# A four-layer cross-attention kernel on eight cores: one-hot rows on ScalarE, stack loads ahead of the mask row, last output projections by token halves, a new grid

## Chip, cores and metric

One Trainium2 chip, 8 cores, each with its own copy of the program. Every core computes two of the 16 batch entries; nothing is exchanged between cores. The metric is the device time in microseconds of the slowest core.

## What is computed

Four layers follow one another on x (16 x 256 x 512, f32), all attending to the same ctx (16 x 256 x 512):

```python
# L0: channels as sequence, 16 heads of 16 channels, 512 keys; mean and std of the attended values
attn = softmax(mask(q * scale @ k)); mean = attn @ v; ex2 = attn @ (v * v)
x = (instance_norm(x) * sqrt(relu(ex2 - mean * mean)) + mean) * mask
# L1: keys and values from layer_norm(ctx), 16 heads of 32
x = x + tanh(gate) * (softmax(mask(Q @ K.T * scale)) @ V @ Wo.T)
# L2: queries from layer_norm(x); then a feed-forward part of inner width 2048
x = x + attention(layer_norm(x), ctx) @ cproj_w + cproj_b
x = x + gelu(layer_norm(x) @ fc_w + fc_b) @ proj_w + proj_b
# L3: 32 query heads of 16 on 8 key heads, additive mask per token pair
x = layer_norm(attention(x, ctx) @ Wo + bo + x) * gamma + beta
```

Queries, keys, scores and sums are kept at full f32 accuracy: each f32 operand is split into a high part (rounded to fp32r) and a low part (the rest), and a product is three matmuls.

## The kernel before

**Units.** A core works through ten units: L0 for two batches and two channel halves (units 0 to 3), L1 (4, 5), L2 (6, 7), the feed-forward part for both batches together, then L3 (8, 9). A unit's attention runs in steps of four tiles: "S" are scores of 128 queries against all keys (do_scores, L587), whose negated row maxima VectorE (DVE) takes (do_max, L1038, or L1028 with a mask); "R" turns the maxima into rows of the query stack (L607, copied by ScalarE (ACT) at L862); "T" are the transposed scores with the maximum subtracted by the product itself (L628), whose exponential ACT takes (L842); "A" multiplies the probabilities by ones and by the values (L656); "N u o 0/1/2" are the two reciprocals by token halves (do_recip, L1047) and the normalise (do_normalise, L1065) of a group, with the split into high and low.

**Stacks.** The key stack and the query stack hold three copies of 32 rows (high and low parts), a row of the mask (partition 96) and, from partition 97, one-hot rows in the key stack that pick the query's maximum. The projections "J u K" and "J u Q" go from PSUM through ACT (high and raw, do_split, L889 and L897), GpSimd (POOL) or, late in the kernel, DVE (low, L1306 or L1107), a store to DRAM ("bounce", L1477) and 3, 6 or 12 loads into the stack ("stack u K", do_stack, L1499 and L1513). "mask u" is a DMA load of a byte row, a DVE instruction, and a DMA into the stack row (L1569); for units 0 and 1 SyncE (SP) first waits for all four one-hot rows (L1555). In L0 the normalised moments are gathered by eight DMAs (do_gather, L1523); then follow "var" and "y" on POOL and "root" on ACT, which end in L1's input.

**Order.** Nothing is scheduled at run time. PLAN gives each unit a start and offsets for its S, T, R, A and N, EVENTS a time for every other piece; make_script sorts all by time, and each engine, and SP and ACT as DMA queues, runs its pieces in that order, with semaphores between engines. The times are only sort keys. "P u job" and "J u job" are the first and the second half of a projection (do_job) with other work between; "warm" are matmuls without use (L811); "WL" and "WS" load a weight (L923) and split a piece of it (L942 high, L1399 low); "XT", "CT" and "FT" are transposes of inputs (L713); "FL n m" and "FS n m" load and split chunk m of fc_w (n = 0) and proj_w (n = 1) in a ring of three (L1579, L1582, L964, L1287). FL of chunk m waits until fc or proj m - 3 is done. "ln_stats" and "ln_apply" are the layer norms, "bias" and "bias_ff" additions by POOL (L1442, L1448), "mk" the splitting of L3's mask.

**What the change touches.** do_onehot (L1230) is DVE's. SP's order at the start is: store K, store Q, mask 0, stack 0 K, stack 0 Q, ctx_load 1, x 1. POOL sets the query stack to one with three memsets (L1374, L1379, L1380). The O jobs of units 7 and 9 are one piece each (12 matmuls), while those of units 4, 5, 6 (L1, L2) are in two halves; the last group of units 7 and 9 has its low part on DVE (L1071) instead of POOL. The output result goes to x at L1117 or L1120; the last layer norm is L1154 to L1168.

## Time and profile before

| | us |
|---|---|
| median of 3 runs | 669.76 (668.16 to 669.78) |
| profiled execution | 666.74 |
| its slowest core, first to last instruction | 664.9 |
| its cores | 658.6 to 664.9, mean granted clock 0.950 to 0.957 |
| PE busy | 604.4 (91%) |
| DVE busy | 408.7 (61%) |
| ACT busy | 329.2 (50%) |
| POOL busy | 241.7 (36%) |

| stretch of the span | PE busy | what runs |
|---|---|---|
| 0 to 50 us | 27.1 | loads, first projections, first scores |
| 50 to 250 | 195.1 | units 0 to 4 |
| 250 to 300 | 43.7 | end of unit 4, projections of units 5 and 6 |
| 300 to 400 | 91.4 | units 5 to 7 |
| 400 to 520 | 115.7 | end of unit 7, feed-forward from 426 to 516 |
| 520 to 640 | 114.4 | units 8 and 9 |
| 640 to 664.9 | 17.0 | last groups, output projection, layer norm, store |

All rows are of core 6, the slowest. Busy time is that of instructions; the clock column of a window is the granted TensorE clock, 1.00 for 2.4 GHz and 0.50 for 1.2 GHz. In a timeline a row gives start, duration, engine, line, operation, tiles with shape, how many instructions were merged, and in brackets the idle time before with what ended it.

### The profile page before, as it was taken

To read this page: it belongs to the slowest core of one execution; us is meant where nothing else is said; L and a number is where in the kernel's file an instruction comes from. 1 tells how busy PE (TensorE), PEld (TensorE's weight loads), DVE (VectorE), ACT (ScalarE), POOL (GpSimd) and SP (SyncE) were. 2 spreads that over 40 slices of the span, in tenths; PEclk is the share of its full clock that TensorE was granted. 3 is DMA by queue.
4 is the path that set the end of the run, shared out by engine and by line. 5 is a ranking of instruction groups with operands and counts; after the bars stand their busy time and mean duration, and the time that the engine had idled before them with its cause. 6 is when DMAs were issued, how large, how long until landed. Compare 5 with 4: busy or idle time off the path is not lost.

```text
span 664.9 us, 11894 instructions; the slowest of 8 cores (658.6 to 664.9 us)
## 1 busy us (share of the span) xinstructions
PE 604.4 (91%) x4665; PEld 455.1 (68%) x4665; DVE 408.7 (61%) x799; ACT 329.2 (50%) x591; POOL 241.7 (36%) x213
## 2 busy tenths in 40 slices
PE   7359999999999988988998798999999979999995
PEld 5327656566678676777876575778887867778773
DVE  4846687778776365344464877485253375766775
ACT  2106568567876568356537355443243324453440
POOL 5801064425352236966314825282332210102011
PEclk9558999999999999888999899899999969999999
DMA  5342845417223617871955650263430442400001
GB/s 122 101 121 68 171 124 99 92 42 200 64 73 97 161 40 205 219 237 63 250 142 169 175 139 0 59 180 95 118 98 32 126 97 65 127 1 1 2 22 43
DMA packets 50712, 70.50 MB, mean 106 GB/s; under 512 B 6764, under 2 KB 21696, under 8 KB 50656
## 3 DMA queue, kind: packets, MB, share of 16 engines
q1 hardware_dynamic: 43504, 57.94, 33.5%
q10 hardware_dynamic: 7152, 11.80, 6.6%
q8 instruction: 37, 0.61, 0.4%
q14 instruction: 19, 0.16, 0.1%
HBM read 51.22 MB, written 16.25 MB: 101 GB/s over the span
## 4 chain that ended last, share of the span: by engine, by line
PE 73%; DVE 7%; ACT 6%; POOL 5%; issue 4%; DMA 3%; SPq 2%; ACTq 0%; DVEq 0%
PE jobs L266 17%; PE attended L656 17%; PE scores_t L628 10%; PE scores L587 9%; PE scores_t L266 5%; PE scores_t L623 5%; PE scores L266 3%; PE attended L266 3%; ACT probs L842 3%; DVE reciprocals L1047 2%; DMA weights_a_raw<-w_wq 1%; PE scores_t L607 1%; DVE key_stack L1230 1%; DVE minus_max L1038 1%; DMA query_stack<-bounce 1%
## 5 line engine op out<-in xcount | busy, mean ns | idle before, releaser
L842 ACT ACTIVATE probs<-scores_t 128x512 f32<-128x512 f32 x256 | 147.7, 599 | 113.0 <-PE scores_t L628 108.4
L1038 DVE TENSOR_REDUCE minus_max<-scores 128x1 fp32r<-128x512 f32 (+1 forms) x192 | 126.1, 679 | 72.1 <-PE scores L587 71.6
L587 PE MATMUL scores<-key_stack,query_stack 97*128 97x256 f32 (+1 forms) x384 | 113.1, 356 | 26.1 <-DMA query_stack<-bounce 15.6
L628 PEld LDWEIGHTS scores_t<-query_stack,key_stack 101*128 101x128 f32 (+1 forms) x512 | 89.5, 193 | 41.3 <-ACT probs L842 15.7
L628 PE MATMUL scores_t<-query_stack,key_stack 101*128 101x256 f32 (+1 forms) x512 | 110.3, 301 | 5.4 <-ACT probs L842 4.1
L1047 DVE RECIPROCAL reciprocals<-attended 128x128 f32<-128x128 f32 x80 | 73.5, 939 | 54.4 <-PE attended L656 54.4
L587 PEld LDWEIGHTS scores<-key_stack,query_stack 97*128 97x128 f32 x384 | 67.4, 201 | 45.1 <-issue 24.0
L656 PE MATMUL attended<-probs,ones 128*32 128x256 f32 x1024 | 69.4, 389 | 2.3 <-ACT probs L842 2.0
L656 PE MATMUL attended<-probs,values 128*32 128x256 f32 x1024 | 67.9, 382 | 0.0
L1028 DVE CUSTOM_DVE_ANT_0 scores<-scores,mask_clamped 128x256 f32<-128x256 f32 x128 | 51.7, 448 | 21.9 <-PE scores L587 20.7
L862 ACT ACTIVATE query_stack<-scores_t 5x512 fp32r<-5x512 f32 (+2 forms) x48 | 35.2, 734 | 56.3 <-PE scores_t L607 55.5
L1306 POOL TENSOR_TENSOR natural<-natural 128x512 fp32r<-128x512 f32 (+1 forms) x25 | 32.2, 1290 | 74.7 <-ACT natural L897 62.6
L1287 DVE TENSOR_TENSOR ff_chunk<-ff_chunk_raw,ff_chunk 128x512 fp32r<-128x512 f32 x32 | 38.0, 1208 | 19.9 <-ACT ff_chunk L964 19.2
L1392 POOL TENSOR_TENSOR attended_split<-attended_split_raw,attended_split 128x256 fp32r<-128x256 f32 x22 | 17.0, 775 | 86.8 <-DVE attended_split L1067 86.8
L266 PE MATMUL scores_t<-ff_x_split,ff_chunk 128*128 128x512 f32 x192 | 45.5, 389 | 0.0
L656 PEld LDWEIGHTS attended<-probs,values 128*32 128x32 f32 x1024 | 29.5, 109 | 21.7 <-issue 3.2
L623 PE MATMUL scores_t<-key_stack,ident_r 128*128 128x512 f32 x128 | 43.4, 421 | 0.6
L656 PEld LDWEIGHTS attended<-probs,ones 128*32 128x32 f32 x1024 | 26.9, 110 | 24.2 <-ACT probs L842 4.9
L266 PEld LDWEIGHTS scores_t<-ff_x_split,ff_chunk 128*128 128x128 f32 x192 | 36.0, 188 | 7.5
L266 PE MATMUL jobs<-x_split,weights_a 128*128 128x256 f32 (+1 forms) x216 | 35.3, 315 | 5.6 <-POOL x_split L1306 3.2
L1463 POOL TENSOR_TENSOR ff_hidden_split<-ff_hidden_split_raw,ff_hidden_split 128x512 fp32r<-128x512 f32 x16 | 22.0, 1378 | 44.6 <-DVE ff_hidden_split L1292 44.5
L266 PEld LDWEIGHTS jobs<-x_split,weights_a 128*128 128x128 f32 x216 | 30.4, 203 | 9.9 <-issue 5.4
(184 smaller groups left out, 970.6 us busy)
## 6 DMA issues: line engine op xcount, KB each, us to landing
bounce<-natural SPq DMA_DIRECT2D x28, 512.0 KB, 3.7
query_stack<-bounce SPq DMA_DIRECT2D x48, 256.0 KB, 5.5
key_stack<-bounce SPq DMA_DIRECT2D x24, 256.0 KB, 4.8
ff_chunk_raw<-w_fc SPq DMA_DIRECT2D x16, 256.0 KB, 3.2
ff_chunk_raw<-w_proj SPq DMA_DIRECT2D x16, 256.0 KB, 2.8
key_stack<-bounce SPq DMA_DIRECT2D x24, 128.0 KB, 4.4
ctx_raw<-ctx SPq DMA_DIRECT2D x4, 512.0 KB, 6.4
weights_b_raw<-w_wk ACTq DMA_DIRECT2D x2, 1024.0 KB, 9.2
```

What stands on the lines that cost most here:

```text
L266: last = pe.matmul(out, lhs(k, a), rhs(k, b), start=start and k == 0 and n == 0, stop=stop and k == depth - 1 and n == 2)
L587: last = pe.matmul(SB[:, n % 2, i * layer.keys:(i + 1) * layer.keys], stack_q(u, ROW1 + 1, qt, q0 + i * P, P), keys, start=True, stop=True)
L623: pe.matmul(bank, IDR[:, :], mask_split(par)[:, h].rearrange("p k n -> p (k n)"), start=h == HI, stop=False)
L628: last = pe.matmul(bank[:, kk * TOK:(kk + 1) * TOK], KS[0:layer.depth, par, blk, (k % 2) * P:(k % 2 + 1) * P], stack_q(u, layer.depth, qt, ...
L656: last = pe.matmul(OB[32 * c:32 * c + 32, g % 2, part * TOK:(part + 1) * TOK], lhs, PR[:, steps[u, s] % 2, c, kk * TOK:(kk + 1) * TOK], st ...
L842: act.activation(PR[:, steps[u, s] % 2, j, :], AB[:, v % 2, :], ACT.Exp, scale=layer.scale).then_inc(act_done, 1)
L862: act.activation(dst, src, ACT.Copy).then_inc(act_done, 1)
L1028: last = dve.tensor_tensor_reduce(out=o, in0=o, in1=mask_clamped(u % 2)[:, 0, i, :], scale=-1.0, scalar=3.0e38, op0=ALU.add, op1=ALU.min, ...
L1038: dve.tensor_reduce(dst, src, AX.X, ALU.max, negate=True).then_inc(maxima_done, 1)
L1047: dve.reciprocal(RC[:, cols], OB[:, g % 2, cols]).then_inc(recip_done, 1)
L1287: dve.tensor_tensor(w[:, LO, n, :], raw[:, LO, n, :], f32(w[:, HI, n, :]), ALU.subtract).then_inc(ff_lo[n], 1)
L1306: pool.tensor_tensor(d(LO), d(RAW), f32(d(HI)), ALU.subtract).then_inc(lo_done, 1)
```

## The change

1. The eight one-hot copies move from DVE (tensor_copy) to ACT (activation Copy).
2. At the start SP issues the stack of K ahead of the mask row; the load of the mask bytes comes behind the stores of K and Q; the store of J 1 Q comes ahead of the next ctx load. J 1 Q moves ahead of the first scores on PE.
3. The ones of the query stack are set in four memsets of eight slots: one ahead of all, "ones 1" behind the zeros of unit 1's key stack, "ones 2" and "ones 3" (slots 8 to 15, which units 4 and 5 are the first to use) later; units 4 and 5 wait for them.
4. The O jobs of units 7 and 9 get a "P" part. All two-part O jobs are now cut at three groups of four instead of two. In units 7 and 9 the last group is normalised and split by token halves on DVE (do_normalise_half): half 0 behind the first reciprocal, half 1 behind the second. O0 needs half 0 only; O1 waits for half 1 (a_half). J 9 K0 comes between J 7 O0 and P 7 O1.
5. All sort keys are new, so the order within each engine differs in many places. Those that the prediction speaks of: J 5 XT1's low part on POOL ahead of WS k2; WS v2 and J 5 Q1 behind split_ctx 6 and the last WS k2; WL q2 ahead of P 6 K0; mask 5 ahead of unit 3's last gather on SP, A 3 7 1 behind J 5 CT1; bp and bo3 ahead of FL 0 3; bias_ff behind gelu 5 (it was behind gelu 0); fc 3 ahead of proj 0 0; FL 0 7 behind FL 1 6; mk 9 on DVE behind S 8 2 2 (it was ahead of J 9 Q0); ff_out 1 behind J 8 Q0; warm 3 (12 matmuls) behind J 9 Q0; stack 9 K0 and mask 9 behind all chunk loads.

```diff
@@ PLAN @@
-    0: dict(at=0, lead=10.24, rows=1.09, attend=[5.34, 6.93], normal=[2.92, 6.22, 7.33]),
+    0: dict(at=0, lead=10.2, rows=1.11, attend=[5.66, 7.15], normal=[3.64, 6.98, 9.37]),
...
@@ EVENTS @@
...
+    (-72.059, "WS", "w0", 1), (-71.341, "consts", 0), (-63.022, "norm_mask", 0), (-59.1, "onehot", 0, 0), (-52.928, "onehot", 0, 1),
+    (-52.35, "split_ctx", 0), (-50.716, "WS", "w0", 0), (-49.667, "onehot", 0, 2), (-49.142, "split_x", 0), (-48.249, "J", 0, "K"),
+    (-47.872, "WS", "w0", 2), (-47.853, "J", 0, "Q"), (-47.649, "onehot", 0, 3), (-44.537, "stacks", 1), (-44.514, "onehot", 1, 0),
+    (-44.263, "ones", 1), (-43.238, "onehot", 1, 1), (-42.484, "onehot", 1, 2), (-35.911, "mask_load", 0), (-35.466, "stack", 0, "K"),
+    (-33.514, "mask", 0), (-31.676, "stack", 0, "Q"), (-29.673, "warm", 0, 1, "start"), (-28.129, "onehot", 1, 3), (-16.431, "norm0", 0),
...
@@ -343,7 +345,7 @@
     first_group_after_ff = min(n for op, n in groups.items() if op[0] > FF_AFTER)
 
     low_on_dve = {key for key, n in splits.items() if n >= splits[9, "K0"]}
-    attended_on_dve = {(u, UNITS[u][0].groups - 1) for u in (FF_AFTER, len(UNITS) - 1)}
+    attended_by_half = {(u, UNITS[u][0].groups - 1): n for n, u in enumerate((FF_AFTER, len(UNITS) - 1))}
 
 
     pl = Places(nc)
@@ -475,7 +477,7 @@
 
     ident_steps, ident_done, onehot_done = sem("ident_steps"), sem("ident_done"), sem("onehot_done")
     stack_zeroed, stack_ones, identr_done, consts_set = (
-        sem("stack_zeroed"), [sem("stack_ones0"), sem("stack_ones1")], sem("identr_done"), sem("consts_set"))
+        sem("stack_zeroed"), sem("stack_ones"), sem("identr_done"), sem("consts_set"))
     const_in = [sem("const0_in"), sem("const1_in")]
     bv2_in, bp_in, bo3_in, gb_in = sem("bv2_in"), sem("bp_in"), sem("bo3_in"), sem("gb_in")
     in_x, in_c, in_q, in_m, in_mk = [sem("in_x0"), sem("in_x1")], sem("in_c"), sem("in_q"), sem("in_m"), [sem("in_mk0"), sem("in_mk1")]
@@ -486,7 +488,8 @@
     scores_ready, maxima_done = sem("scores_ready"), sem("maxima_done")
     act_ready, act_done = sem("act_ready"), sem("act_done")
     av_done, recip_done, norm_done = sem("av_done"), sem("recip_done"), sem("norm_done")
-    a_hi, a_lo = sem("a_hi"), sem("a_lo")
+    a_hi, a_lo, a_half, half_raw, half_high = (
+        sem("a_hi"), sem("a_lo"), sem("a_half"), sem("half_raw"), sem("half_high"))
     job_ready, bank_free, lo_done = sem("job_ready"), [sem("bank_free0"), sem("bank_free1")], sem("lo_done")
     nat_stored = [sem(f"nat_stored{n}") for n in range(NAT_SLOTS)]
     nat_moved = {(name, par): sem(f"moved_{name}_{par}") for name in ("K", "Q", "K0", "K1", "Q0", "Q1") for par in range(2)}
@@ -702,8 +705,9 @@
                         pe.wait_ge(ident_done, 2)
                 bank = FB[:, k % 2, :]
                 n = int(job[-1]) if job[-1].isdigit() else 0
+                cut = 3 if job[0] == "O" else 2
                 of4, of2 = ((range(4), range(2)) if part is None else
-                            (range(2 * part, 2 * part + 2), range(part, part + 1)))
+                            ((range(cut), range(cut, 4))[part], range(part, part + 1)))
                 if job[1:2] == "T":
                     src = (norm_source(u)[0] if job[0] == "C" else
                            XN[:, nat_slot[f"f{b}" if job[0] == "F" else u]] if job[0] == "F" or name == 2 else X[:, b])
@@ -746,6 +750,8 @@
                     for g in of4:
                         if n == 0:
                             pe.wait_ge(a_lo, attended[u, g] + 1)
+                        elif (u, g) in attended_by_half:
+                            pe.wait_ge(a_half, attended_by_half[u, g] + 1)
                         last = exact_product(pe, bank, lambda _, h: AS[:, h, g, n * P:(n + 1) * P],
                                              lambda _, h: weight_part(key, h)[:, g, :], 1, start=g == 0, stop=g == 3)
                 if part != 0:
@@ -788,10 +794,12 @@
                     return
                 pe.wait_ge(m_moved[u % 2], mask_moves(u))
                 if u < 2:
-                    pe.wait_ge(stack_ones[u], 1)
+                    pe.wait_ge(stack_ones, u + 1)
                     pe.wait_ge(onehot_done, 4 * u + 4)
                     pe.wait_ge(consts_set, 1)
                     pe.wait_ge(identr_done, 1)
+                if u in (4, 5):
+                    pe.wait_ge(stack_ones, u - 1)
                 if name == 3:
                     pe.wait_ge(mk_lo, u - 7)
 
@@ -975,6 +983,14 @@
                 if m == HT - 1:
                     act.activation(ST8[:, 9:10], ST8[:, 8:9], ACT.Exp, scale=0.0)
 
+            def do_onehot(par, r):
+
+                if par == 0 and r == 0:
+                    act.wait_ge(ident_done, 2)
+                dst = KS[ROW1:L0.depth, par, :, :].rearrange("p (a r f) n -> p a r (f n)", a=2, r=4)[:, :, r, :]
+                src = OHF[ROW1:L0.depth, r:r + 1].unsqueeze(2).to_broadcast([L0.depth - ROW1, 2, 2 * TOK])
+                act.activation(dst, src, ACT.Copy).then_inc(onehot_done, 1)
+
             for op in script:
                 if op[0] == "T":
                     do_exp(*op[1:])
@@ -991,6 +1007,8 @@
                     do_weight_load(op[1])
                 elif op[0] == "WS":
                     do_weight_high(*op[1:])
+                elif op[0] == "onehot":
+                    do_onehot(*op[1:])
                 elif op[0] == "norm_sum":
                     do_norm_sum(*op[1:])
                 elif op[0] == "root":
@@ -1065,11 +1083,19 @@
                 dve.tensor_tensor(AS_RAW[:, LO, o, :], OB[:, g % 2, TOK:2 * TOK], RC[:, :], ALU.mult).then_inc(norm_done, 1)
                 dve.wait_ge(norm_done, g + 1)
                 dve.tensor_copy(AS[:, HI, o, :], AS_RAW[:, LO, o, :]).then_inc(a_hi, 1)
-                if (u, o) in attended_on_dve:
-                    dve.wait_ge(a_lo, attended[u, o])
-                    dve.wait_ge(a_hi, attended[u, o] + 1)
-                    dve.tensor_tensor(AS[:, LO, o, :], AS_RAW[:, LO, o, :], f32(AS[:, HI, o, :]),
-                                      ALU.subtract).then_inc(a_lo, 1)
+
+            def do_normalise_half(u, o, half):
+
+                g, n, cols = groups[u, o], attended_by_half[u, o], slice(half * P, (half + 1) * P)
+                raw, high, low = AS_RAW[:, LO, o, cols], AS[:, HI, o, cols], AS[:, LO, o, cols]
+                dve.wait_ge(recip_done, 2 * g + 1 + half)
+                dve.tensor_tensor(raw, OB[:, g % 2, TOK + half * P:TOK + (half + 1) * P], RC[:, cols],
+                                  ALU.mult).then_inc(half_raw if half == 0 else norm_done, 1)
+                dve.wait_ge(*((half_raw, n + 1) if half == 0 else (norm_done, g + 1)))
+                dve.tensor_copy(high, raw).then_inc(half_high if half == 0 else a_hi, 1)
+                dve.wait_ge(*((half_high, n + 1) if half == 0 else (a_hi, attended[u, o] + 1)))
+                dve.wait_ge(a_lo, attended[u, o] + half)
+                dve.tensor_tensor(low, raw, f32(high), ALU.subtract).then_inc(a_half if half else a_lo, 1)
 
             def do_value(u, job):
 
@@ -1223,19 +1249,18 @@
                     dve.wait_ge(c_hi, 1)
                     dve.tensor_tensor(CS[:, LO], CTX[:, :], f32(CS[:, HI]), ALU.subtract).then_inc(c_lo, 1)
 
-            def do_onehot(par, r):
-
-                dst = KS[ROW1:L0.depth, par, :, :].rearrange("p (a r f) n -> p a r (f n)", a=2, r=4)[:, :, r, :]
-                src = OHF[ROW1:L0.depth, r:r + 1].unsqueeze(2).to_broadcast([L0.depth - ROW1, 2, 2 * TOK])
-                dve.tensor_copy(dst, src).then_inc(onehot_done, 1)
-
             dve.wait_ge(ident_done, 2)
             dve.tensor_copy(IDR[:, :], IDF[:, :]).then_inc(identr_done, 1)
             for op in script:
                 if op[0] == "S":
                     do_max(*op[1:])
                 elif op[0] == "N":
-                    do_normalise(*op[1:3]) if op[3] == 2 else do_recip(*op[1:])
+                    if op[3] and op[1:3] in attended_by_half:
+                        do_normalise_half(op[1], op[2], op[3] - 1)
+                    elif op[3] == 2:
+                        do_normalise(*op[1:3])
+                    if op[3] < 2:
+                        do_recip(*op[1:])
                 elif op[0] == "J":
                     job, name = op[2], UNITS[op[1]][0].name
                     if op[1:] in low_on_dve:
@@ -1259,8 +1284,6 @@
                     dve.wait_ge(w_hi, n + 1)
                     dve.tensor_tensor(WA[:, LO, part], WA_RAW[:, LO, part], f32(WA[:, HI, part]),
                                       ALU.subtract).then_inc(w0_lo, 1)
-                elif op[0] == "onehot":
-                    do_onehot(*op[1:])
                 elif op[0] == "mask":
                     do_mask(op[1])
                 elif op[0] == "norm0" and op[1] % 2 == 0:
@@ -1371,13 +1394,13 @@
             pool.memset(ONES3[:, 16:32], 1.0)
             pool.memset(ONES3[:, 32:48], 0.0).then_inc(consts_set, 1)
             pool.memset(f32(KS[0:ROW1, 0, :, :]), 0.0).then_inc(stack_zeroed, 1)
-            pool.memset(f32(QS[:, 0, 0:8, :]), 1.0).then_inc(stack_ones[0], 1)
+            pool.memset(f32(QS[:, 0, 0:8, :]), 1.0).then_inc(stack_ones, 1)
             for op in script:
-                if op[0] == "stacks":
-                    if op[1] == 1:
-                        pool.memset(f32(KS[0:ROW1, 1, :, :]), 0.0).then_inc(stack_zeroed, 1)
-                        pool.memset(f32(QS[:, 0, 8:16, :]), 1.0)
-                        pool.memset(f32(QS[:, 1, :, :]), 1.0).then_inc(stack_ones[1], 1)
+                if op[0] == "stacks" and op[1] == 1:
+                    pool.memset(f32(KS[0:ROW1, 1, :, :]), 0.0).then_inc(stack_zeroed, 1)
+                elif op[0] == "ones":
+                    par, first = ((1, 0), (0, 8), (1, 8))[op[1] - 1]
+                    pool.memset(f32(QS[:, par, first:first + 8, :]), 1.0).then_inc(stack_ones, 1)
                 elif op[0] == "J":
                     u, job = op[1:]
                     if (u, job) in splits and (u, job) not in low_on_dve:
@@ -1386,7 +1409,7 @@
                         pool.wait_ge(*job_freed(u, job))
                         v = V[:, u % 2, :].rearrange("p (a c) -> p a c", c=32)
                         pool.tensor_tensor(v[:, :, 16:32], v[:, :, 0:16], v[:, :, 0:16], ALU.mult).then_inc(v_ready, 1)
-                elif op[0] == "N" and op[3] == 2 and op[1:3] in attended and op[1:3] not in attended_on_dve:
+                elif op[0] == "N" and op[3] == 2 and op[1:3] in attended and op[1:3] not in attended_by_half:
                     pool.wait_ge(a_hi, attended[op[1:3]] + 1)
                     o = op[2]
                     pool.tensor_tensor(AS[:, LO, o, :], AS_RAW[:, LO, o, :], f32(AS[:, HI, o, :]), ALU.subtract).then_inc(a_lo, 1)
@@ -1485,7 +1508,9 @@
                 if u >= 2:
                     sp.wait_ge(act_ready, last_t[u - 2] + 1)
                 if u < 2:
-                    sp.wait_ge(*((stack_zeroed, u + 1) if job == "K" else (stack_ones[u], 1)))
+                    sp.wait_ge(*((stack_zeroed, u + 1) if job == "K" else (stack_ones, u + 1)))
+                if u in (4, 5) and job == "Q1":
+                    sp.wait_ge(stack_ones, u - 1)
                 if job[0] == "K" and name == 3:
                     sp.wait_ge(zeroed, 3 * (u - 7))
                 sp.wait_ge(nat_stored[slot], stored_before[u, job] + 16)
```

## Rows read from the trace of the kernel before

**Rows 1.** Page, its first line.
```profile
span 664.9 us, 11894 instructions; the slowest of 8 cores (658.6 to 664.9 us)
```

**Rows 2.** Chain in order of time, 0 to 62 us: start, duration, what.
```profile
1.25 9.62 DMA weights_a_raw<-w_wq
...
19.17 8.63 DVE key_stack L1230
...
32.44 7.67 DMA query_stack<-bounce
...
52.25 2.56 PE jobs L266 x6
```

**Rows 3.** Timelines of DVE, POOL and SP's queue, 0 to 62 us.
```profile
14.15 2.98 DVE L1230 CAST key_stack<-onehot 5x1024 fp32r<-5x1024 f32 x3
...
23.73 3.50 POOL L1380 MEMSET query_stack<- 128x4096 f32 x1
...
16.60 2.39 SPq L1477 DMA_DIRECT2D bounce<-natural  x2
...
31.55 1.32 SPq L1513 DMA_DIRECT2D query_stack<-bounce  x3
```

**Rows 4.** Timelines of POOL and ACT, 258 to 310 us.
```profile
262.64 2.51 POOL L1399 TENSOR_TENSOR weights_b<-weights_b_raw,weights_b 128x512 fp32r<-128x512 f32 x2
...
276.95 1.75 POOL L1399 TENSOR_TENSOR weights_c<-weights_c_raw,weights_c 128x512 fp32r<-128x512 f32 x1
...
298.71 1.68 ACT L942 ACTIVATE weights_a<-weights_a_raw 128x512 fp32r<-128x512 f32 x3 [1.73 <-DMA weights_a_raw<-w_wq]
300.41 1.02 ACT L862 ACTIVATE query_stack<-scores_t 5x1024 fp32r<-5x1024 f32 x1
```

**Rows 5.** DMA issues, 0 to 62 us: KB each, median us to landing.
```profile
bounce<-natural SPq DMA_DIRECT2D x4, 512.0 KB, 3.2
...
query_stack<-bounce SPq DMA_DIRECT2D x3, 256.0 KB, 6.2
```

**Rows 6.** Windows: length, busy PE, PEld, DVE, ACT, POOL, clock, DMA share, GB/s.
```profile
47.70:55.70 8.00, 8.00 (x25) 6.41 (x24) 4.49 (x8) 3.83 (x7) 0.00 (x0) 0.50 0.01 2
```

**Rows 7.** Timeline of PE, 262 to 310 us, the four waits.
```profile
266.43 2.26 PE L266 MATMUL jobs<-x_split,weights_a 128*128 128x256 f32 x12 [2.85 <-POOL x_split L1306]
283.61 0.36 PE L266 MATMUL jobs<-ctx_split_high,weights_b 128*128 128x256 f32 x1 [1.79 <-issue]
...
295.42 0.72 PE L266 MATMUL jobs<-weights_c,ctx_split_high 128*128 128x512 f32 x2 [1.15 <-POOL weights_c L1399]
304.53 2.63 PE L266 MATMUL jobs<-x_split,weights_a 128*128 128x256 f32 x12 [1.67 <-issue]
```

**Rows 8.** Timelines of PE and DVE, 402 to 446 us.
```profile
421.49 4.78 PE L811 MATMUL scores<-ident_r 128*128 128x512 f32 x14
...
433.00 8.59 DVE L1287 TENSOR_TENSOR ff_chunk<-ff_chunk_raw,ff_chunk 128x512 fp32r<-128x512 f32 x5
```

**Rows 9.** Page, part 6: KB each, median us from issue to landing.
```profile
ff_chunk_raw<-w_fc SPq DMA_DIRECT2D x16, 256.0 KB, 3.2
```

**Rows 10.** Timelines of DVE, POOL and PE, 520 to 550 us.
```profile
526.73 0.69 DVE L1107 TENSOR_TENSOR x_split<-x_split_raw,x_split 128x512 fp32r<-128x512 f32 x1 [1.48 <-ACT x_split_raw L889]
...
532.31 2.73 DVE L1107 TENSOR_TENSOR natural<-natural 128x512 fp32r<-128x512 f32 x1 [3.83 <-ACT natural L897]
...
529.82 4.68 POOL L1442 TENSOR_TENSOR x<-x,out_bias 128x1024 f32<-128x1024 f32 x2
...
535.89 1.56 PE L587 MATMUL scores<-key_stack,query_stack 97*128 97x256 f32 x4 [2.83 <-DVE minus_max L1028]
```

**Rows 11.** Windows, the stretch with the half clock behind 533 us.
```profile
533.50:543.80 10.30, 7.62 (x27) 6.42 (x28) 8.12 (x33) 1.45 (x3) 1.00 (x1) 0.50 0.55 122
```

**Rows 12.** Timelines of DVE and PE, 636 to 665 us.
```profile
651.82 1.77 DVE L1047 RECIPROCAL reciprocals<-attended 128x128 f32<-128x128 f32 x2 [4.64 <-PE attended L656]
...
654.96 3.70 PE L266 MATMUL jobs<-weights_b,attended_split 128*128 128x512 f32 x15 [0.91 <-DVE attended_split L1071]
```

39 lines of the change are left out of this document (19 added, 20 removed), and 136 rows, old and new, of the table EVENTS.

## Prediction

> **What bounds the kernel now.** I read the page first: TensorE (PE) is busy 91% (the table above) of a span of 664.9 us [rows 1], so time is to be had only where PE waits, or where it runs at the half clock. The stretches of 10 us show where that is: the first 50 us, four places between 262 and 305 us, the passage from the feed-forward to the last layer (530 to 544), and the last 12 us. Between them PE is 90 to 100% busy at full clock, and no edit to another engine can gain there.
>
> The chain of waits for the start is in order of time: after the first projections it stands on one VectorE (DVE) cast into key_stack, the fourth one-hot row, 8.63 us, and later on the landing of the last query-stack DMA, 7.67 us [rows 2]. The timeline tells why the cast was long: the first three took 2.98 us together, and the slow one lies beside three GpSimd (POOL) memsets of which the last ends at 27.2 [rows 3]. The SyncE (SP) queue is in program order, and "mask 0" waits for all four one-hot rows, so the nine stack DMAs behind it were issued from 28.8 to 32.9 only.
>
> **The change, part by part.**
>
> *One-hot rows on ScalarE (ACT), stack before mask.* Eight ACT copies 5x1024 come in. The nearest row is an ACT copy of just that form, 1.02 us [rows 4]; eight are 8.2 us, all before the first softmax, where ACT has little else to do. Two lie ahead of the split of the query weights, whose data land at 1.25 + 9.62 = 10.9 [rows 2]; ACT is free for them from 8.8, so they end at 10.8, covered. At twice the price, x's split would be 2 us late. On DVE 8 casts go (some 13 us in the start), hidden from now on.
>
> New order on SP: store K, store Q, load mask, K stack, mask row, Q stack. The stores still go at 16.6 and end at 19.0 [rows 3]; K's takes 3.2 us to land [rows 5], so the K stack goes at 19.8. Six issues of 0.47 end at 22.6, the mask row (0.8) at 23.4, and the third Q issue starts at 24.4. Its landing takes 6.2 (median) to 7.7 [rows 2, 5], and perhaps 1 less, as the 1 MB of ctx and x now comes later. First scores: 29.6 to 32.1, taken 31.1 against 40.2: **9.1 us** (8.1 to 10.6). What could be late next is the mask byte row, now loaded behind both stores; it needs some 2.5 us and has 3.
>
> *J 1 Q ahead of the first scores.* It cost PE 2.56 us in the stream, at half clock (the stretch to 55.7 shows 0.50) [rows 2, 6]. It now lies in PE's idle 9 us. The work that moves up would have run at full clock later, so half is gained: **1.3** (1.3 to 2.6). Its store on SP now precedes ctx_load 1; it is ready near 30 and only those loads are queued behind, 50 us ahead of need.
>
> *Memsets of the query stack in three steps.* POOL's first 8.8 us become 5.3; the two others (1.8 us each) land in gaps of POOL of 3 to 23 us. Cost 0.
>
> *New grid, unit 5 to 6.* PE waits four times, 2.85 + 1.79 + 1.15 + 1.67 = 7.5 us [rows 7]. The first is for the second x_split low. POOL did it behind two weight pieces, 2.51 us [rows 4]; these now come behind it, but J 5 XT1 itself stands behind J 5 V1's second half: P 5 Q0 starts 2.4 to 2.9 earlier. The second: WS v2 and J 5 Q1 (1.75 + 1.29 [rows 4]) move behind the ctx split and the last k2 piece, which gives 3 us; but the o1 weights land when they did, so P 4 O0 now waits for their last low piece, some 2 us. The third stays at 1 us. The fourth hung on q2's load, issued after J 6 K0 and awaited until 298.7 [rows 4]; it now waits only for J 4 O1, 5 us sooner. Following the POOL queue through, P 6 K0 comes 2.3 earlier and P 6 Q0 2.6 with some scores already done. **2.6** (0 to 3.5). Against it: "mask 5" now precedes the gather of unit 3 on SP, and PE does A 3 7 1 some 2.3 us later. var 3 is then 2.8 late; root 3 had stood 2.8 behind J 5 K1, so this is just covered.
>
> *Unit 7's output projection.* DVE normalises token half 0 first; P 7 O0 takes three groups, J 7 O0 one. J 9 K0 now lies between O0 and O1. The layer norm ends 0.6 earlier and the 14 warm matmuls, 4.78 us [rows 8], start as much sooner; fc 0 stood right behind them. **0.8** (0 to 1.6).
>
> *Feed-forward.* 384 matmuls back to back; nothing to gain but one wait of 0.7. fc 3 now follows fc 2 directly. FL 0 3 is issued when fc 0 ends, lands 3.2 later [rows 9], and its split takes 1.5: 4.7 against the 5.4 of fc 1 and fc 2, cover 0.7. FL 0 7 stands behind FL 1 6 on SP: ready 1.3 before use. Cost **0** (0 to 3).
>
> *Into the last layer.* J 9 Q0's low part took DVE 2.73 us against 0.69 undisturbed, beside POOL's 4.68 us of biases; S 8 0 2 waited 2.83 for it, and PE had idled before [rows 10]. The clock then stood at 0.50 for 10.3 us with PE busy 7.6 [rows 11]. Now mk 9 comes behind S 8 2 2 on DVE; the biases, queued behind mk 9 on POOL, follow it out of the way. ff_out 1 lies behind J 8 Q0 low, so J 9 XT0 is 1 us late, but 12 of the warm matmuls move behind J 9 Q0 and fill the wait for the stack. Stall: 2.0. Clock: from 0 to 3.8 (half of 7.6); DVE needs 0.82 per maximum there, so I take 1.3. **3.3** (1 to 5.8).
>
> *Last output projection.* After attention DVE ran two reciprocals (1.77), the normalise, and PE then 15 matmuls in 3.7 [rows 12]. By halves, J 9 O0 starts 1.5 earlier, O1's first nine matmuls run beside half 1, and the end is bound by DVE: x, stats, centre, twice. Worked through: **1.0** (0.5 to 1.3). The halves add two small DVE instructions, inside that number.
>
> *New waits elsewhere* from an order changed everywhere: no row can show them. The trace's own small PE waits at unit borders are 0.3 to 1.4 us; I take **2** lost (0 to 8).
>
> Sum: 9.1 + 1.3 + 2.6 + 0.8 + 3.3 + 1.0 - 2 = **16.1 us**. The profiled execution took 666.7 for a span of 664.9; it would be 650.6. The median of the runs is 669.8, 3.0 above it, so I predict 669.8 - 16.1 = **653.7**.
>
> The long cast beside a memset agrees with the Trainium skill's page "SBUF — State Buffer", section "Who interferes with whom": VectorE in a two-port mode and GpSimd exclude each other for a whole instruction, and ScalarE waits for nobody. The same section says that a VectorE operation with two SBUF inputs is held by a GpSimd one that reads SBUF; it speaks against the place that the feed-forward bias gets, the third rival.
>
> **The rivals.**
>
> 1. *The middle gives back.* The gather behind mask 5, or another crossing of queues, leaves only the start: 10.4 gained, and y 3 3 us late. 669.8 - 7.4 = 662.4. For it: root 3's cover is equal to the delay. Against: POOL's queue there gets shorter. 12%.
> 2. *The start is bound by something else*, so that the cast's end does not bring the stacks: the mask byte, or nine DMAs that land as slowly as before. Half of 9.1 is lost: 658.3. Against: in the rows PE, ACT and DVE have nothing due then. 8%.
> 3. *The bias beside the chunk splits.* bias_ff moves from behind gelu 0 to behind gelu 5. In its old place five chunk subtractions took 8.59, 1.7 each instead of 0.69 [rows 8]. Beside FS 0 7, FS 1 7 and FS 0 8 it adds 3.1, less 1.3 cover, and the old 0.7 wait goes: about 1 us, 655. 8%, as the rows show such lengthening twice; inside the range. (As a rule it is in the Trainium skill, "SBUF — State Buffer", "Who interferes with whom".)
> 4. *Chunk loads starve PE: slower.* SP now holds FL 0 m behind FL 1 m-1 of a later matmul. Were each of 13 reloads late by one proj half, 1.36 us, it would cost 17.7, more than the 16.1: 671.4. It decides once a chunk takes over 4.5 us to be ready instead of 3.2. 4%.
> 5. *All ends good*: 10.6 + 2.6 + 3.5 + 1.6 + 5.8 + 1.3 = 25.4: 644.4; with half of the excess 649. 10%.
>
> **How the numbers follow.** Forecast 58%, the rivals 12, 8, 8, 4 and 10. The range leaves out the slower case, half of the first rival and the best ends: 646 to 662. A change under 0.3% (2 us) can't be told from none. Faster by more: 0.94 (all but rival 4 and a corner of rival 1); within: 0.02; slower: 0.04.
>
> **What would show it.** First scores near 31 us, and no DVE one-hot; ACT copies of about 1 us. P 5 Q0's wait for x_split under 1 us. No 2.7 us subtraction before the first maxima of unit 8, and a shorter stretch at 0.50 there. From the last attention matmul to the end about 12 us instead of 13. The forecast is wrong if the first scores come after 34, or if fc and proj matmuls show waits on chunk loads.

## The result and the profile after

The kernel after takes 649.56 us (median of 4, 648.9 to 650.52), the kernel before 668.96 beside it (667.61 to 669.78): ratio 0.971 [0.968, 0.974], 19.4 us less where 16.1 were predicted, and inside the range of 646 to 662. The profiled execution took 648.9 us, with cores from 642.4 to 647.1 (before 658.6 to 664.9 [rows 1]). For w1, w2, w3 and v2, the last four kernels of the experiments, only cores with a mean granted clock of 0.95 or more are read (w1 and w2: 0 to 3, w3: 2 to 5, v2: 4 and 5) and no ratio is given, as some cores of most of their executions, and of the kernel before beside them, showed 0.93 or less and were slower.

The page of the kernel after, its first lines:

```profile
span 647.1 us, 11903 instructions; the slowest of 8 cores (642.4 to 647.1 us)
...
PE 603.9 (93%) x4665; PEld 453.9 (70%) x4665; DVE 392.9 (61%) x797; ACT 337.6 (52%) x599; POOL 238.9 (37%) x214
```

PE does the same work (603.9 us busy, 604.4 before) in a shorter span: nothing became cheaper on it, it waits less. Chain of waits for the start, after, in order of time (start, duration, what):

```profile
19.09 2.48 DMA mask_bytes<-mask_row
...
24.14 0.77 SPq L1594
...
25.91 5.11 DMA query_stack<-bounce
```

The 8.63 us cast of [rows 2] is gone from it. Timeline of the same stretch (start, duration, engine, line, operation):

```profile
17.31 4.83 ACT L992 ACTIVATE key_stack<-onehot 5x1024 fp32r<-5x1024 f32 x5
...
21.60 2.52 DVE L1208 TENSOR_SCALAR mask_row<-mask_bytes 1x512 fp32r<-1x512 uint8 x1 [4.08 <-DMA mask_bytes<-mask_row]
22.04 1.80 POOL L1403 MEMSET query_stack<- 128x2048 f32 x1
22.66 2.87 PE L268 MATMUL jobs<-x_split,weights_a 128*128 128x512 f32 x6
...
31.11 1.19 PE L590 MATMUL scores<-key_stack,query_stack 97*128 97x512 f32 x2 [5.58 <-DMA query_stack<-bounce]
```

An ACT copy takes 0.97 (4.83 for five), although POOL's memset of the key stack (18.58 to 22.09) runs beside most of them. J 1 Q stands at 22.66 in PE's idle time. The mask row of DVE, one partition wide, now takes 2.52 where it took 0.42 in the kernel before, clear of any memset:

```profile
17.05 0.42 DVE L1182 TENSOR_SCALAR mask_row<-mask_bytes 1x512 fp32r<-1x512 uint8 x1
```

To find the rest I put the start of each job's first matmul of all eight cores side by side. Medians in us; "gained" is the step's own:

| up to | before | after | gained | predicted |
|---|---|---|---|---|
| first scores, S 0 0 0 | 40.0 | 30.6 | 9.3 | 9.1 |
| T 0 1 1 (J 1 Q passed) | 56.5 | 45.6 | 1.6 | 1.3 |
| T 4 3 0 (units 0 to 4) | 259.2 | 248.4 | -0.1 | "elsewhere" |
| T 6 2 0 (unit 5 to 6) | 350.3 | 337.7 | 1.7 | 2.6 |
| T 7 3 3 | 401.6 | 388.6 | 0.5 | "elsewhere" |
| fc 0 (entry) | 422.9 | 409.9 | -0.1 | 0.8 |
| proj 15 1 (feed-forward) | 512.3 | 497.1 | 2.2 | 0 |
| T 8 0 0 (into the last layer) | 537.9 | 520.0 | 2.7 | 3.3 |
| A 9 7 1 | 648.9 | 631.0 | 0.0 | "elsewhere" |
| last matmul | 656.5 | 637.4 | 1.2 | 1.0 |

Sum 19.1 (19.0 from the rounded steps), of which "elsewhere" is +0.4; it was predicted at -2. A single row is good to some 0.5 us: the median of each core's own stretch gives 1.4 in the row of J 1 Q, 1.3 for unit 5 to 6, 1.8 for the feed-forward and -0.7 in the row of A 9 7 1, and the other rows within 0.2.

Unit 5 to 6, timeline after, against the four waits of [rows 7]:

```profile
254.95 4.56 PE L268 MATMUL jobs<-x_split,weights_a 128*128 128x256 f32 x36
...
264.54 1.31 POOL L1422 TENSOR_TENSOR weights_d_low<-weights_d_raw,weights_d_high 128x512 fp32r<-128x512 f32 x1
...
265.91 0.50 PE L268 MATMUL jobs<-weights_d_high,attended_split 128*128 128x512 f32 x1 [2.90 <-POOL weights_d_low L1422]
```

The first wait, 2.85 for x_split, is gone, and so are the second and the fourth; the third is 1.22. P 4 O0 waits 2.90 for o1's last low piece instead (I had put it at some 2).

Into the last layer, timeline and one window after, against [rows 10, 11]:

```profile
508.12 0.66 PE L717 MATMUL jobs<-ident,x 128*128 128x128 f32 x4 [0.78 <-DVE x L1321]
...
514.71 2.91 PE L819 MATMUL scores_t<-ident_r 128*128 128x512 f32 x12
...
516.58 0.69 DVE L1133 TENSOR_TENSOR natural<-natural 128x512 fp32r<-128x512 f32 x1 [4.89 <-ACT natural L905]
...
519.04 0.50 PE L590 MATMUL scores<-key_stack,query_stack 97*128 97x256 f32 x2 [0.95 <-DVE minus_max L1046]
```
```profile
522.90:526.30 3.40, 3.40 (x13) 3.02 (x13) 1.90 (x10) 0.93 (x2) 0.00 (x0) 0.50 0.00 0
```

J 9 Q0's low part takes 0.69 instead of 2.73, S 8 0 2 waits 0.95 instead of 2.83, and the half clock lasts 3.4 us instead of 10.3. J 9 XT0's wait of 0.78 for ff_out 1 is the small loss that was forecast.

The tail, timeline after, against [rows 12]:

```profile
634.60 5.79 PE L268 MATMUL jobs<-weights_b,attended_split 128*128 128x512 f32 x24
634.74 0.96 DVE L1065 RECIPROCAL reciprocals<-attended 128x128 f32<-128x128 f32 x1 [4.12 <-PE attended L659]
```

PE no longer stops inside the projection. From the first reciprocal to the end of the span are 12.4 us (647.1 - 634.7), before 13.1 (664.9 - 651.8). By the median core the last matmul comes 1.2 us sooner behind A 9 7 1 and the end of the span 0.9, as the work behind the last matmul takes 0.3 longer.

### The profile page after: what moved, and what is told of

Same layout as the page of the kernel before. It is cut to its first block, busy times and chain, and to the rows that moved or that the text cites. A ratio compares the mean times of both kernels' runs of the same rounds, so it can differ in the third digit from the quotient of the medians.

```text
span 647.1 us, 11903 instructions; the slowest of 8 cores (642.4 to 647.1 us)
## 1 busy us (share of the span) xinstructions
PE 603.9 (93%) x4665; PEld 453.9 (70%) x4665; DVE 392.9 (61%) x797; ACT 337.6 (52%) x599; POOL 238.9 (37%) x214
## 4 chain that ended last, share of the span: by engine, by line
PE 76%; ACT 7%; DVE 5%; POOL 4%; DMA 3%; issue 3%; SPq 2%; DVEq 0%; ACTq 0%; POOLq 0%
PE jobs L268 17%; PE attended L659 17%; PE scores_t L631 10%; PE scores L590 8%; PE scores_t L268 7%; PE scores_t L626 6%; PE scores L268 3%; PE attended L268 3%; ACT probs L850 3%; DMA value_bias<-w_bv 2%; PE scores_t L610 1%; SPq L1548 1%; PE jobs L717 1%; DVE minus_max L1056 1%; POOL natural L1329 1%
## 5 line engine op out<-in xcount | busy, mean ns | idle before, releaser
L590 PE MATMUL scores<-key_stack,query_stack 97*128 97x256 f32 (+1 forms) x384 | 111.3, 349 | 9.3 <-DMA query_stack<-bounce 5.6
L631 PEld LDWEIGHTS scores_t<-query_stack,key_stack 101*128 101x128 f32 (+1 forms) x512 | 88.4, 194 | 41.2 <-ACT probs L850 15.5
L631 PE MATMUL scores_t<-query_stack,key_stack 101*128 101x256 f32 (+1 forms) x512 | 112.0, 304 | 3.6 <-ACT probs L850 2.5
L1329 POOL TENSOR_TENSOR natural<-natural 128x512 fp32r<-128x512 f32 (+1 forms) x25 | 31.7, 1267 | 64.2 <-ACT natural L905 44.0
L1310 DVE TENSOR_TENSOR ff_chunk<-ff_chunk_raw,ff_chunk 128x512 fp32r<-128x512 f32 x32 | 31.3, 993 | 30.5 <-ACT ff_chunk L972 30.1
L972 ACT ACTIVATE ff_chunk<-ff_chunk_raw 128x512 fp32r<-128x512 f32 x32 | 19.8, 630 | 38.2 <-DMA ff_chunk_raw<-w_proj 26.9
L1486 POOL TENSOR_TENSOR ff_hidden_split<-ff_hidden_split_raw,ff_hidden_split 128x512 fp32r<-128x512 f32 x16 | 21.4, 1338 | 45.4 <-DVE ff_hidden_split L1315 45.4
```

Source lines behind the costliest of these rows:

```text
L590: last = pe.matmul(SB[:, n % 2, i * layer.keys:(i + 1) * layer.keys], stack_q(u, ROW1 + 1, qt, q0 + i * P, P), keys, start=True, stop=True)
L631: last = pe.matmul(bank[:, kk * TOK:(kk + 1) * TOK], KS[0:layer.depth, par, blk, (k % 2) * P:(k % 2 + 1) * P], stack_q(u, layer.depth, qt, ...
L1310: dve.tensor_tensor(w[:, LO, n, :], raw[:, LO, n, :], f32(w[:, HI, n, :]), ALU.subtract).then_inc(ff_lo[n], 1)
L1329: pool.tensor_tensor(d(LO), d(RAW), f32(d(HI)), ALU.subtract).then_inc(lo_done, 1)
```

## Experiments

There are twelve kernels, each with one question. "First scores" and other starts are medians of the cores as in the table; profile rows are of the slowest core unless another is named.

### What the start's 9 us hang on: four kernels made from the one before

```diff
 s1_act: do_onehot to ACT, the last two ahead of norm_sum 0 1
-                dve.tensor_copy(dst, src).then_inc(onehot_done, 1)
+                act.activation(dst, src, ACT.Copy).then_inc(onehot_done, 1)
 s2_order: K stack ahead of mask row 0
-    (-33.379, "mask", 0)
+    (-33.2, "mask", 0)
 s3_both: both of these
 s4_memset: POOL's memsets behind its part of J 0 V
-    (-23.093, "stacks", 1)
+    (-10, "stacks", 1)
```

> The kernel before with one edit: the eight one-hot casts are ACT copies (those of unit 1 ahead of norm_sum 0 1). SP's order stays: mask row 0 ahead of the K stack. My theory: what held the start was the 8.63 us cast beside POOL's memsets, and on ACT it takes about 1.0. The stores end at 19.0, the mask row is issued there, six K issues follow to 22.7, the third Q issue starts near 24.1: first scores at 31.5 (30 to 32.5) against 40.2, and the whole time about 9 less, 660. Rival 'order': the gain came from the K stack ahead of the mask row; then this kernel's first scores stay above 36. Rival 'landing': nine DMAs issued earlier land as much later, first scores above 35.

> The kernel before with one edit: on SP the K stack goes ahead of mask row 0; the one-hot casts stay on DVE. My theory: the mask row still waits for the 8.63 us cast (27.8), only the six K issues (2.8 us) leave the path behind it: Q stack issued by 30, first scores near 37.2 (36 to 38.5), time about 3 less than before, 666. Rival 'order': first scores near 31, time 660.

> The kernel before with both edits, one-hot copies on ACT and the K stack ahead of mask row 0. My theory: the edits do not add up; with the cast gone the order is worth nothing but the time in which the mask row is not ready: first scores 31 to 31.5 as in the kernel after (31.1), time 660 (9 less than before). If order and cast were worth their sum, it would be 3 us below the kernel with ACT copies alone.

> The kernel before with one edit: POOL's three memsets of 'stacks 1' come behind its part of J 0 V instead of beside the one-hot casts. My theory (a DVE cast is held for the length of a POOL memset): the fourth cast takes about 1.0 us instead of 8.63, with DVE still doing it; first scores near 31.5; the casts of unit 1 or other DVE work beside the later memsets (some 30 to 39) get longer instead. Rival 'the cast itself': it stays near 8 us because of the 5-partition broadcast source or its place, and first scores stay at 40.

| kernel | first scores | last matmul | ratio to before |
|---|---|---|---|
| before | 40.0 | 656.5 | 1 |
| s1_act | 34.1 | 651.7 | 0.992 [0.989, 0.995] |
| s2_order | 35.5 | 652.0 | 0.992 [0.990, 0.995] |
| s3_both | 31.9 | 647.5 | 0.989 [0.985, 0.993] |
| s4_memset | 31.9 | 648.5 | 0.992 [0.989, 0.995] |
| after | 30.6 | 637.4 | 0.971 [0.968, 0.974] |

Timeline of s4_memset:

```profile
19.55 1.29 DVE L1230 CAST key_stack<-onehot 5x1024 fp32r<-5x1024 f32 x2
...
27.25 3.50 POOL L1378 MEMSET key_stack<- 96x4096 f32 x1
...
32.68 1.19 PE L587 MATMUL scores<-key_stack,query_stack 97*128 97x512 f32 x2 [7.92 <-issue]
```

With DVE still doing the casts and SP's old order, moving one item of POOL (its three memsets) makes two casts take 1.29 us (0.65 each, against 8.63), and the first scores come 8.1 us sooner. That is the cause, shown by itself: the cast was held by the memsets. The engine that copies matters only because ACT is not held: in s1_act it takes 1.04 a copy. But then the next DVE instruction beside the memsets is the victim. Timelines of s1_act and of s2_order:

```profile
21.14 2.00 ACT L984 ACTIVATE key_stack<-onehot 5x1024 fp32r<-5x1024 f32 x2
21.76 6.07 DVE L1272 CAST query_mask<-query_mask_bytes 128x512 f32<-128x512 uint8 x1
22.28 0.76 SPq L1571 DMA_DIRECT2D key_stack<-mask_row  x1
```
```profile
19.19 9.21 DVE L1230 CAST key_stack<-onehot 5x1024 fp32r<-5x1024 f32 x2
...
27.88 0.76 SPq L1569 DMA_DIRECT2D key_stack<-mask_row  x1
...
35.35 1.19 PE L587 MATMUL scores<-key_stack,query_stack 97*128 97x512 f32 x2 [10.97 <-DMA query_stack<-bounce]
```

In s1_act the query mask's cast took 6.07 (0.43 elsewhere), and the first scores did not wait for it. My 31.5 for this kernel was 2.6 too early: in ACT's order the fourth copy stands behind WS w0 2 and starts at 21.14, so the mask row went at 22.28 and not at 19.0. Here the order on SP pays: s3_both gains another 2.2. s2_order alone gained 4.5 where I had 3; the cast still took 9 us, but the six K DMAs were out of the way and the last query stack landed some 5 us after its issue (7.67 before). The edits do not add up, 5.9 + 4.5 against 8.1, as expected; that the order would still be worth 2.2 once the cast is gone was not.

By the median core the start's gain is still there at the last matmul in s3_both (8.1 and 9.0), s4_memset (8.1 and 8.0) and s2_order (4.5 and 4.5), and 1.1 of it is lost in s1_act (5.9 and 4.8). The whole time goes by the slowest core and fell less: the ratio of s4_memset, 0.992, is some 5.6 us. The traces show where that went. With the feed-forward order of the kernel before, the stretch from fc 0 to proj 15 1 takes 88.5 to 94.9 us from core to core in these five kernels, behind a wait of 0.7 to 4.4 us at proj 1 0, or of 1.7 at proj 0 0; the slowest core of s4_memset is one with 94.5. In the kernel after every core takes 87.1 or 87.2. So of the change's 19.1 us by the median core, 9 are in the start.

### J 1 Q in the idle time

```diff
-    (-11.741, "J", 1, "Q")
+    (2.9, "J", 1, "Q")
```

> The kernel after with one edit: J 1 Q goes back from PE's idle time ahead of the first scores to its old neighbourhood, before T 0 0 3 (and its store on SP behind ctx_load 1). My theory: those 6 matmuls cost 2.5 us in the stream at the half clock; the lead over the kernel before at T 0 1 1 falls from 11.2 to about 9.1, first scores unchanged (31 +- 1), the whole time 1.3 to 2.1 more than the kernel after: 651.4. Rival (DVE's maxima set the pace of this stage, so PE has room for it): no loss, 649.6.

Ratio 0.976 [0.972, 0.980]. From the first scores to T 0 1 1 it takes 16.4 us against 14.9 in the kernel after: 1.5 lost (0.9 by each core's own stretch), where the theory had 2.1. The whole is 3.2 later at the last matmul: 1.5 is this, 1.0 a later start (31.7 against 30.6, where the cores of the two kernels spread over 3.6 and 2.5), which the edit may or may not cause, and 0.7 stays open.

### Projections by halves

```diff
-    (306.641, "P", 7, "O0"), (309.719, "P", 7, "O1"), (473.796, "P", 9, "O0"), (479.329, "P", 9, "O1")
-    (307.488, "J", 7, "O0"), (473.98, "J", 9, "O0")
+    (307.6, "J", 7, "O0"), (474.8, "J", 9, "O0")
-    attended_by_half = {(u, UNITS[u][0].groups - 1): n for n, u in enumerate((FF_AFTER, len(UNITS) - 1))}
+    attended_by_half = {}
+    (do_normalise does the low part of these groups again, as at L1071 of the kernel before)
```

> The kernel after with the output projections of units 7 and 9 undone: normalise by whole groups, no early part of three groups. My theory: end of the last attention to the end of the span grows by 1.0 (0.5 to 1.3), and the entry to the feed-forward (last attention matmul of unit 7 to fc 0) by 0.8: 1.8 in all, 651.4. Rival (the end is bound by the layer norm on DVE, the entry by the warm matmuls): under 0.5, 649.8.

Ratio 0.978 [0.974, 0.982]. T 7 3 3 to fc 0 took 23.0 us against 21.4, and A 9 7 1 to the last matmul 7.6 against 6.4: 1.6 and 1.2, together 2.8 where I had 1.8. (By each core's own stretch the entry is 22.5 against 21.4, with two cores at 24.0: 1.1 on six of the eight.) Timeline of this kernel at the entry to the feed-forward:

```profile
395.35 1.46 DVE L1090 TENSOR_TENSOR attended_split<-attended_split_raw,attended_split 128x256 fp32r<-128x256 f32 x1
...
396.86 0.50 PE L268 MATMUL jobs<-weights_d_high,attended_split 128*128 128x512 f32 x1 [1.33 <-DVE attended_split L1090]
```

The subtraction takes 0.42 in this kernel's tail and 1.46 here, beside POOL's subtraction for ff_x_split (1.26 from 395.26). So the halves are worth 1.1 to 1.6 at this place within the new grid, yet before to after the entry gained nothing. What the new grid lost there can be read from the traces. Timelines of PE and DVE at the entry, before and then after:

```profile
411.31 0.50 PE L266 MATMUL jobs<-weights_d_high,attended_split 128*128 128x512 f32 x1 [1.56 <-DVE attended_split L1071]
...
414.87 1.60 PE L266 MATMUL jobs<-x_split,weights_k 128*128 128x256 f32 x12
415.07 0.69 DVE L1120 TENSOR_TENSOR x<-jobs,x 128x512 f32<-128x512 f32 x1 [2.06 <-PE jobs L266]
...
419.78 0.66 PE L713 MATMUL jobs<-ident,x_normed 128*128 128x128 f32 x4 [0.69 <-DVE x_normed L1146]
```
```profile
398.17 1.59 PE L268 MATMUL jobs<-x_split,weights_k 128*128 128x256 f32 x12
...
402.55 0.69 DVE L1146 TENSOR_TENSOR x<-jobs,x 128x512 f32<-128x512 f32 x1 [0.66 <-PE jobs L268]
...
407.06 1.97 PE L717 MATMUL jobs<-ident,x_normed 128*128 128x128 f32 x8 [1.91 <-DVE x_normed L1172]
```

The twelve matmuls on weights_k are J 9 K0, 1.6 us. Before, they lay behind the output projection and filled PE's wait for the layer norm. Now they lie between O0 and O1, so the second half of x, which the layer norm needs, is ready later: J 7 O1 ends 11.2 us behind T 7 3 3 before, 12.7 in u2_halves_back, which has the new order without the halves, and 11.1 in the kernel after. The halves pay for J 9 K0's new place. Of the 0.4 by which J 7 FT0 then starts sooner than before (15.6 against 16.0 behind T 7 3 3) nothing reaches fc 0, as the transposes and warm matmuls behind the longer wait take 0.5 more; the granted clock is 0.72 in the mean there (408 to 412 us, core 2).

### Into the last layer

```diff
 u3_mk9_back
-    (408.094, "mk", 9)
+    (384.9, "mk", 9)
 w2_warm_back
-    (387.491, "warm", 3, 12, "end")
+    (375.0, "warm", 3, 12, "end")
```

> The kernel after with one edit: mk 9 on DVE goes ahead of J 9 Q0 again. POOL's order stays, so its two bias additions (4.7 us) follow mk 9 and lie beside DVE's low part of J 9 Q0. My theory: that subtraction takes 2 to 2.7 us instead of 0.69, the wait of S 8 0 2 grows from 0.95 to about 3, and the time by 2 (1 to 3): 651.6. Rival (the gain into the last layer came from the 12 warm matmuls behind J 9 Q0, not from this): subtraction long or not, the wait stays under 1.5 and the time within 0.5 of the kernel after.

> The kernel after with one edit: the 12 warm matmuls 'warm 3' go back from behind J 9 Q0 to between J 9 XT0 and J 9 XT1. From J 9 XT0 to T 8 0 0 the kernel before took 18.5 us, after 14.9; with mk 9 alone put back 16.3. Theory (the other half of that gain is the warm matmuls' place, which fills the wait for the stack and keeps the clock up): PE idles 2 us or more ahead of S 8 0 0, the stretch at 0.50 behind it is longer than the 3.4 us of after, and J 9 XT0 to T 8 0 0 takes 16 to 17: time 1.5 to 2 more, 651.5. Rival (filler matmuls only take the place of idle time): under 0.5.

J 9 XT0 to T 8 0 0 takes 18.5 us before, 14.9 after, 16.3 with mk 9 back and 16.6 with the warm matmuls back. The two edits thus carry 1.4 and 1.7 of 3.6. The whole time of u3_mk9_back, ratio 0.972 [0.969, 0.975], can't be told from that of the kernel after, and at the last matmul it is 2.1 later, of which 1.0 was there at the first scores; the theory had 2. So this rests on the stretch alone, which took 15.9 to 16.4 on its eight cores against 14.6 to 15.3. Timeline of u3_mk9_back:

```profile
517.16 4.73 POOL L1465 TENSOR_TENSOR x<-x,out_bias 128x1024 f32<-128x1024 f32 x2
...
519.67 2.77 DVE L1133 TENSOR_TENSOR natural<-natural 128x512 fp32r<-128x512 f32 x1 [3.84 <-ACT natural L905]
...
523.28 0.50 PE L590 MATMUL scores<-key_stack,query_stack 97*128 97x256 f32 x2 [2.10 <-DVE minus_max L1046]
```

Timeline and windows of w2_warm_back, core 0:

```profile
514.74 1.56 PE L590 MATMUL scores<-key_stack,query_stack 97*128 97x256 f32 x4 [2.74 <-DVE minus_max L1046]
```
```profile
517.00:521.00 4.00, 4.00 (x17) 3.52 (x17) 2.72 (x14) 0.83 (x2) 0.00 (x0) 0.50 0.00 0
521.00:526.00 5.00, 5.00 (x24) 4.32 (x23) 2.62 (x12) 2.39 (x5) 0.00 (x0) 0.69 0.00 0
```

The subtraction went back to 2.77 as soon as the biases lay beside it. S 8 0 2 then waited 2.10, where I had expected about 3. Without the warm matmuls between J 9 Q0 and the scores, S 8 0 2 waited 2.74 on this core, although the subtraction took 0.69. I had expected PE to idle ahead of S 8 0 0; it does so on cores 1 and 3 (1.7, and 0.95 at S 8 0 2), and not on 0 and 2. PE then stood at the half clock for longer than the 3.4 us of the kernel after. The waits are thus of two origins, and both rivals ("only the warm matmuls", "only filler") fall.

### The feed-forward

```diff
-    (332.973, "bias_ff")
+    (314.85, "bias_ff")
```

> The kernel after with one edit: bias_ff on POOL goes back from behind gelu 5 to behind gelu 0. In the kernels before and after, the stretch from fc 0 to the last proj took 89.8 and 88.3 us (median of the cores); before had one wait of 0.9 at proj 1 0, after none. Theory (the bias additions beside the first chunk subtractions made that wait): the wait at proj 1 0 returns, a chunk subtraction there takes 1.7 instead of 0.7, and the stretch is 1.0 to 1.5 longer: 651. Rival (it was the order of fc and of the chunk loads): the stretch stays at 88.3 and the time at that of the kernel after.

fc 0 to proj 15 1 takes 88.4 us against 87.1 in the kernel after and 89.4 in the one before (89.0 by each core's own stretch): 1.3 of the 2.2 are the place of bias_ff. The wait of the kernel before, and then the timeline of this one, core 0:

```profile
440.58 1.62 PE L266 MATMUL scores<-ff_chunk,ff_hidden_split 128*128 128x512 f32 x6 [0.71 <-POOL ff_hidden_split L1463]
```

```profile
414.58 5.21 POOL L1471 TENSOR_TENSOR x<-x,value_bias 128x1024 f32<-128x1024 f32 x2
415.56 1.96 DVE L1310 TENSOR_TENSOR ff_chunk<-ff_chunk_raw,ff_chunk 128x512 fp32r<-128x512 f32 x1 [2.31 <-ACT ff_chunk L972]
...
420.33 4.68 DVE L1310 TENSOR_TENSOR ff_chunk<-ff_chunk_raw,ff_chunk 128x512 fp32r<-128x512 f32 x4
...
423.86 1.66 PE L268 MATMUL scores<-ff_chunk,ff_hidden_split 128*128 128x512 f32 x6 [0.47 <-DVE ff_chunk L1310]
```

A subtraction takes 1.96 in place of 0.69 beside the bias. The four behind it took 1.17 each (4.68), when the bias was over and POOL was splitting the hidden part; the wait at proj 1 0 is back, with 0.47. In the kernel before, each of the eight cores has a wait at proj 0 0 or proj 1 0, of 0.7 to 2.6 us; after, none has one. The remaining 0.9 must lie in what else differs, the order of fc, proj and the chunk loads; it was not taken apart.

### Unit 5 to 6

```diff
-    (148.18, "J", 5, "XT1")
+    (149.5, "J", 5, "XT1")
-    (161.608, "WL", "q2")
+    (165.5, "WL", "q2")
```

> The kernel after with two edits in the passage from unit 5 to 6: J 5 XT1 goes back behind the first two k2 weight pieces on PE, ACT and POOL, and the load of q2's weights back behind J 6 K0 on ACT. Theory: P 5 Q0 waits for the second x_split low again, about 2.5 (two pieces on POOL), and P 6 Q0 waits 1 to 1.7 for q2's weights; P 4 O0's wait of 2.90 for o1's last piece takes back up to 1 of the first. T 4 3 0 to T 6 2 0 grows from 89.3 by 2.6 (1.7 to 3.5): 652. Rival (the passage is bound by POOL's weight pieces, whatever their order): P 4 O0's wait shrinks by what P 5 Q0's grows, sum under 1.

T 4 3 0 to T 6 2 0 takes 91.8 us against 89.3: 2.5, as by theory, but not by the path I gave. (By each core's own stretch it is 91.0 against 89.2, 1.8; the four cores lie between 89.8 and 92.8.) Timeline and windows, core 2:

```profile
257.16 7.04 PE L268 MATMUL jobs<-x_split,weights_a 128*128 128x256 f32 x36 [3.15 <-POOL x_split L1329]
...
268.90 0.50 PE L268 MATMUL jobs<-weights_d_high,attended_split 128*128 128x512 f32 x1 [1.22 <-POOL weights_d_low L1422]
```
```profile
257.00:261.00 4.00, 3.84 (x18) 3.85 (x19) 0.00 (x0) 0.00 (x0) 3.26 (x4) 0.50 0.00 1
261.00:265.00 4.00, 4.00 (x36) 3.54 (x39) 0.00 (x0) 2.32 (x5) 1.16 (x1) 0.77 0.15 49
```

The wait for x_split is back with 3.15, and P 4 O0 gives back 1.7 of it, from 2.90 to 1.22. Behind the 3.15 the clock stood at 0.50 until 261 and the same 36 matmuls took 7.04 us instead of 4.56; in the kernel after the clock is 1.00 there, and 0.50 for 3.4 us behind its own wait of 2.90, at 266.9. The load of q2, though moved back, made no wait at P 6 Q0: it landed at 287.2, and P 6 Q0 starts at 294.3, held by nothing. In the kernel before the load landed at 298.7 and P 6 Q0 followed at 304.5. So for this order of jobs the place of the load does not make the fourth wait of [rows 7]; what took that wait away is not shown.

### Two versions meant to be faster

```diff
 v1
+    (-11.5, "J", 1, "K")      was 3.434
+    (-11.0, "ones", 1)        was -44.263
+    (154.6, "WS", "k2", 3)    was 154.428
+    (301.4, "zero_keys", 9)   the two key-stack memsets of "zero 9", which was 308.211
 v2: the first two, and
+    (282.0, "J", 8, "K0")     was 278.724
```

> A version meant to beat the kernel after, with four edits in four places: J 1 K too ahead of the first scores (PE idles 5.6 us there); the memset 'ones 1' behind POOL's part of J 1 K; weight piece k2 3 behind o1 2 on ACT and POOL; the key-stack memsets of 'zero 9' ahead of J 6 FT0. From the profile of the kernel after I expect: J 1 K saves the 2.49 us it took at half clock, 1.3 to 2.5; the mask row is ready 1 us sooner (its DVE instruction took 2.52 instead of 0.42 beside that memset), first scores about 1.0 sooner; P 4 O0 waits 1.6 instead of 2.9; J 7 FT0 1.0 sooner. Sum 5 (3 to 6): 644.6. Rival (what is gained early is given back at the next waits, which hang on DMAs and other engines): under 2, 648.

> A second version meant to beat the kernel after, with what paid in the first and one new edit: J 1 K ahead of the first scores and 'ones 1' behind it, as there; k2 3 and the key-stack memsets stay where the kernel after has them, as their gain was given back or nil; J 8 K0, which waits 2.59 for POOL's x_split ahead of unit 7's first scores, goes behind S 7 0 1. Expected: 2.2 from the start as measured there, and from the border of units 6 and 7 1.0 (0 to 2.5) if the first stacks of unit 7 have landed by then; time 646.4. Rival (S 7 0 0 waits for its query stack instead, and nothing is gained at the border): 647.4, level with the first version or 0.5 above.

v1 takes 646.91 us, ratio 0.967 [0.964, 0.970] to the kernel before, against 0.971 of the kernel after; its last matmul comes 2.5 sooner. That beats the kernel before clearly and the kernel after by a little (the two intervals overlap), with half of the 5 I expected. From the first scores to T 0 1 1 it takes 13.1 us instead of 14.9, and 12.8 to 13.1 on every core: 1.8 is J 1 K, done in idle time. The other three edits gave nothing. Timeline of v1:

```profile
22.76 0.66 DVE L1208 TENSOR_SCALAR mask_row<-mask_bytes 1x512 fp32r<-1x512 uint8 x1 [5.80 <-DMA mask_bytes<-mask_row]
...
31.84 1.19 PE L590 MATMUL scores<-key_stack,query_stack 97*128 97x512 f32 x2 [4.32 <-DMA query_stack<-bounce]
...
261.66 0.50 PE L268 MATMUL jobs<-weights_d_high,attended_split 128*128 128x512 f32 x1 [1.62 <-POOL weights_d_low L1425]
...
279.20 0.71 PE L268 MATMUL jobs<-weights_c,ctx_split_high 128*128 128x512 f32 x2 [2.81 <-ACT natural L905]
```

The mask row was quick again (0.66), yet the first scores stayed (30.5 against 30.6), as the landing of the last stack spreads by more than that. P 4 O0's wait shrank to 1.62, and P 6 V0's grew from 1.22 to 2.0 (median; 2.81 on this core), so that T 4 3 0 to T 6 2 0 took 89.2 as in the kernel after. The memsets at another place left T 7 3 3 to fc 0 at 21.4.

v2's start is as v1's (T 0 1 1 at 43.8). J 8 K0's wait of 2.59 is gone, but now S 7 0 0 waits 2.0 and 4.4 on the two cores, as the rival had it. It starts 1.2 sooner than in v1, yet T 7 3 3 comes at 387.6, later than v1's 386.2: putting J 8 K0 behind the scores loses some 1.5. Its whole time, 647.65 from a single execution, is about what the rival had (647.4), and v1 stays the best of the four.

## Why the prediction came out as it did

- **Start, 9.1:** measured 9.3. The mechanism is shown by s4_memset, the path through SP by s3_both. The cast took 8.63 us beside the memsets and 0.65 clear of them, and an ACT copy 0.97 beside one. That agrees with the Trainium skill, "SBUF — State Buffer", "Who interferes with whom": VectorE in a two-port mode and GpSimd shut each other out for a whole instruction, and ScalarE waits for nobody. I had named the mask byte row as the next to be late, and it was, by 1.5 us against my 22.6, because its own DVE instruction met a memset (2.52 instead of 0.42).
- **J 1 Q, 1.3:** 1.6 in the table, 0.9 to 1.5 by undoing it.
- **Unit 5 to 6, 2.6:** 1.7. The x_split order is right (1.8 to 2.5 by undoing it). The step that failed is the fourth wait, which I laid to q2's load; putting the load back brought no wait. P 4 O0's new wait was 2.9 and not 2. Behind T 4 3 0, P 6 K0 came 0.7 sooner and not 2.3.
- **Unit 7's projection, 0.8:** -0.1 at fc 0. The layer norm was to end 0.6 sooner, and J 7 FT0 does start 0.4 sooner. The step that failed is that fc 0 would follow: the transposes and warm matmuls behind the longer wait (1.91 instead of 0.69) take 0.5 more. The term also left out what makes it small: the halves bring 1.1 to 1.6, and J 9 K0's place between O0 and O1, which I named without a price, costs 1.4.
- **Feed-forward, 0:** 2.2. This is the term that failed most. I had bounded it by 0 to 3 of loss and made bias_ff beside the chunk splits a rival that costs 1. Its old place was the costly one (1.3), and the variable waits at proj 0 0 and proj 1 0 went too. A chunk subtraction is 0.99 us in the mean after (31.3 us for 32) where it was 1.21 before, so the third rival had the sign wrong.
- **Into the last layer, 3.3:** 2.7 from proj 15 1; 3.6 from J 9 XT0, less 0.9 for the late ff_out 1. The stall of S 8 0 2 fell by 1.9 (2.0 in the sum) and the stretch at 0.50 from 10.3 to 3.4 us; what the clock alone gave back was not separated.
- **Last projection, 1.0:** 1.2 at the last matmul, 0.9 at the end of the span.
- **Elsewhere, -2:** +0.4. New waits came (R 1 4 1.34, J 8 K0 2.59), and old ones went (S 7 0 2's 2.1). Taking the small waits of before as a pure loss was the second error, of 2.4. It has its root in the first paragraph of the prediction, which says that PE is 90 to 100% busy at full clock between the places it lists. A window of the kernel before says otherwise (window, length, busy PE, clock, DMA share, GB/s):

```profile
370.00:380.00 10.00, 6.85 (x52) 0.83 0.48 131
```

That is the border of units 6 and 7, where S 7 0 0 and S 7 0 2 waited 1.0 and 2.1 us (medians). There was time to be had there, and the change took some of it.

The errors in feed-forward (+2.2) and elsewhere (+2.4), less 1.8 at the two places in the middle and the entry and 0.6 into the last layer, plus 0.7 from the terms near their size, make the 3 us between 16.1 and 19.1. The total is near the forecast in part by luck: the start and the last layer were understood, while four of the other terms missed by 0.9 to 2.4 and partly cancelled. Of the rivals, the first, second and fourth did not come: the middle kept the gain, the first scores came at 30.6, and no fc or proj of the kernel after waits on a chunk.

## What to carry to other kernels

When an instruction in the chain is several times its usual length, look first at what another engine does in that same stretch: moving that neighbour can give nearly the whole gain (8.1 of 9.3 us here), with no change to the slow instruction. Idle time of PE ahead of a wait that cannot be shortened is a place for later work, as long as its inputs are there; each of J 1 Q and J 1 K gave 1 to 2 us. Work that moves from behind a job to ahead of it costs its whole length on the path through that job, as J 9 K0 did. A wait that is taken away at one queue's item can be paid at the next item of the same queue, so follow the queue on to the next consumer before counting the gain, and count an order that changes as able to remove waits as well as to add them. Look at all cores: a wait that varies from core to core costs the slowest one more than the median tells.

## What was not expected of the hardware

- Small DVE instructions are held beside POOL memsets too: a 1x512 one took 2.52 us instead of 0.42, a 128x512 cast of bytes 6.07 instead of 0.43, in s1_act.
- The price of a wait of PE was more than the wait. Behind 3.15 us of it, in w3_mid_back, 36 matmuls took 7.04 us, with the granted clock at 0.50 for the first 4 us and 0.77 in the mean of the next 4; without it, in the kernel after, they took 4.56 at 1.00.
